# First attention of a two-layer decoder: the combine of the two softmax maps and the split of the maxima move between VectorE, ScalarE and GpSimd

## The edit

After the turned output stands in PSUM, ScalarE copies the 18 used columns of each 32 to a new SBUF tile `oc` (`copy_o`, after the exponentials of step 13, and of step 5 for the second half). VectorE only takes the reciprocals of the sums, from `oc`, one step later (`invert`). GpSimd multiplies them by the weights, scales `oc` in place, adds the two maps and adds the result to x, in each half instead of once for a batch. The split of the maxima moves from VectorE to GpSimd for the batches 1 to 7, in the order: split of half 0 of the next batch, combine of half 0, split of half 1, combine of half 1. TensorE waits for the copy (`o_copied`) where it waited for the scaling (`o_scaled`).

```diff
-        ov = sb("ov", [P, QUADS * TPB * ROWT, 2, HEADW_A], F32, attn0)
-        od = sb("od", [P, QUADS, TPB, ROWT, HEADW_A], F32, attn0)
+        oc = [sb(f"oc{i}", [P, 2 * TPB * ROWT, 2, VCOLS], F32, attn0) for i in range(2)]
+        od = [sb(f"od{i}", [P, 2, TPB, ROWT, HEADW_A], F32, attn0) for i in range(2)]
...
# GpSimd
+            def split_max(b, half):
+                pool.wait_ge(a_used, b * A_TILES + (half + 1) * (A_TILES // 2))
+                pool.wait_ge(m_turned, b * 2 + half - 1)
+                whole = nmax[half][:].rearrange("p t r g -> p t (r g)")
+                part = mpart[half][:].rearrange("p t m r g -> p t m (r g)")
+                c.link(nc.gpsimd.tensor_copy(part[:, :, 0, :], whole))
+                nc.gpsimd.tensor_tensor(part[:, :, 1, :], whole, part[:, :, 0, :], ALU.subtract).then_inc(m_split, 1)
+            def combine(b, half):
+                pool.wait_ge(o_inverted, b * 2 + half + 1)
+                r, turned = rs[half], oc[half][:, :, :, 0:HEADW_A]
+                c.link(nc.gpsimd.tensor_tensor(r[:], r[:], coef[:].unsqueeze(1).broadcast_to([P, 2 * TPB * ROWT, 2]), ALU.mult))
+                scaled = nc.gpsimd.tensor_tensor(turned, turned, r[:].unsqueeze(3).broadcast_to([P, 2 * TPB * ROWT, 2, HEADW_A]), ALU.mult)
+                scaled.then_inc(o_scaled, 1)
+                pool.wait_ge(o_scaled, b * 2 + half + 1)
+                c.link(nc.gpsimd.tensor_tensor(od[half][:].rearrange("p q t r w -> p (q t r) w"), oc[half][:, :, 0, 0:HEADW_A],
+                                               oc[half][:, :, 1, 0:HEADW_A], ALU.add))
+                xb = x[:, b * TPB:(b + 1) * TPB, :].rearrange("p t (r q w) -> p q t r w", r=ROWT, w=HEADW_A)
+                for q in range(2):
+                    last_add = nc.gpsimd.tensor_tensor(xb[:, 2 * half + q], xb[:, 2 * half + q], od[half][:, q], ALU.add)
+                last_add.then_inc(x_added, 1)
             def step(b, s, turn, first, last):
-                pool.wait_ge(o_scaled, (b + 1) * 2)
-                if not first:
-                    pool.wait_ge(x_added, b)
-                c.link(nc.gpsimd.tensor_tensor(od[:].rearrange("p q t r w -> p (q t r) w"), ov[:, :, 0, :], ov[:, :, 1, :], ALU.add))
-                xb = x[:, bass.ds(b * TPB, TPB), :].rearrange("p t (r q w) -> p q t r w", r=ROWT, w=HEADW_A)
-                for q in range(QUADS):
-                    last_add = nc.gpsimd.tensor_tensor(xb[:, q], xb[:, q], od[:, q], ALU.add)
-                last_add.then_inc(x_added, 1)
+                if not last:
+                    split_max(b + 1, 0)
+                combine(b, 0)
+                if not last:
+                    split_max(b + 1, 1)
+                combine(b, 1)
...
# TensorE, turn_max and times_v
-                    pe.wait_ge(o_scaled, ...)
+                    pe.wait_ge(o_copied, ...)
...
# ScalarE
+            def copy_o(b, half):
+                act.wait_ge(o_turned, b * 2 + half + 1)
+                if b > 0:
+                    act.wait_ge(x_added, b * 2 + half - 1)
+                nc.scalar.activation(oc[half][:].rearrange("p n u c -> p n (u c)"),
+                                     ps[:, BANK_O[half], :].rearrange("p (n c) -> p n c", c=P // ROWT)[:, :, 0:VPAIR], ACT.Copy).then_inc(o_copied, 1)
...
+                    if k == COMBINE_LAG:
+                        copy_o(b, 0)
+                    if k == COMBINE_LAG - B_TILES // 2 and not first:
+                        copy_o(b - 1, 1)
                     if k == SAVE_LAG:
                         save_o(b, 0)
...
# VectorE
-            def combine(b, half):
-                turned = ps[:, BANK_O[half], :].rearrange("p (n c) -> p n c", c=P // ROWT)
...
-                c.link(nc.vector.reciprocal(r[:], turned[:, :, HEADW_A:VPAIR:VCOLS]))
-                c.link(nc.vector.tensor_tensor(r[:], r[:], coef[:].unsqueeze(1).broadcast_to([P, 2 * TPB * ROWT, 2]), ALU.mult))
...
-                nc.vector.tensor_tensor(ov[:, rows], turned[...], r[:]..., ALU.mult).then_inc(o_scaled, 1)
+            def invert(b, half):
+                dve.wait_ge(o_copied, b * 2 + half + 1)
+                if b > 0:
+                    dve.wait_ge(o_scaled, b * 2 + half - 1)
+                nc.vector.reciprocal(rs[half][:], oc[half][:, :, :, HEADW_A]).then_inc(o_inverted, 1)
...
-                        if k == B_TILES // 2 - 1:
-                            split_max(b + 1, 0)
-                        if k == B_TILES - 1:
-                            split_max(b + 1, 1)
-                    if k == COMBINE_LAG:
-                        combine(b, 0)
-                    if k == COMBINE_LAG - B_TILES // 2 and not first:
-                        combine(b - 1, 1)
+                    if k == COMBINE_LAG + 1:
+                        invert(b, 0)
+                    if k == COMBINE_LAG + 1 - B_TILES // 2 and not first:
+                        invert(b - 1, 1)
```

More of the change, by code:

```diff
@@ L320, in build @@
         pv_done, o_saved = sem("pv_done"), sem("o_saved")
-        o_turned, o_scaled, x_added = sem("o_turned"), sem("o_scaled"), sem("x_added")
+        o_turned, o_copied, o_inverted, o_scaled, x_added = sem("o_turned"), sem("o_copied"), sem("o_inverted"), sem("o_scaled"), sem("x_added")
         m_split, m_turned, m_copied = sem("m_split"), sem("m_turned"), sem("m_copied")
@@ L729, in turn_max @@
                 if b > 1 or (b == 1 and half):
-                    pe.wait_ge(o_scaled, 2 * b - 2 + half)
+                    pe.wait_ge(o_copied, 2 * b - 2 + half)
                 pe.wait_ge(m_split, b * 2 + half + 1)
@@ L765, in times_v @@
                     if b * 2 + half >= 2:
-                        pe.wait_ge(o_scaled, b * 2 + half - 1)
+                        pe.wait_ge(o_copied, b * 2 + half - 1)
                     if half == 0:
@@ L1167, in _ @@
             save_o(BATCH - 1, 1)
+            copy_o(BATCH - 1, 1)
             load_table(ACT.Sqrt)
@@ L1348, in max_a @@
                 g, r = a // ROWT, HEAD_ORDER[a % ROWT]
+                if a % (A_TILES // 2) == 0 and b > 0:
+                    dve.wait_ge(m_split, 2 * b - 1 + a // (A_TILES // 2))
                 dve.wait_ge(a_full, b * A_TILES + (a + 1))
@@ L1360, in split_max @@
                 nc.vector.tensor_tensor(part[:, :, 1, :], whole, part[:, :, 0, :], ALU.subtract).then_inc(m_split, 1)
-            def combine(b, half):
-                turned = ps[:, BANK_O[half], :].rearrange("p (n c) -> p n c", c=P // ROWT)
[L1365 to L1368, removed]
-                    dve.wait_ge(o_scaled, b * 2 + half - 1)
-                dve.wait_ge(o_turned, b * 2 + half + 1)
-                c.link(nc.vector.reciprocal(r[:], turned[:, :, HEADW_A:VPAIR:VCOLS]))
-                c.link(nc.vector.tensor_tensor(r[:], r[:], coef[:].unsqueeze(1).broadcast_to([P, 2 * TPB * ROWT, 2]), ALU.mult))
-                rows = slice(2 * TPB * ROWT * half, 2 * TPB * ROWT * (half + 1))
-                nc.vector.tensor_tensor(ov[:, rows], turned[:, :, 0:VPAIR].rearrange("p n (u c) -> p n u c", u=2)[:, :, :, 0:HEADW_A],
-                                        r[:].unsqueeze(3).broadcast_to([P, 2 * TPB * ROWT, 2, HEADW_A]), ALU.mult).then_inc(o_scaled, 1)
+            def invert(b, half):
+                dve.wait_ge(o_copied, b * 2 + half + 1)
+                if b > 0:
+                    dve.wait_ge(o_scaled, b * 2 + half - 1)
+                nc.vector.reciprocal(rs[half][:], oc[half][:, :, :, HEADW_A]).then_inc(o_inverted, 1)
             for a in range(A_TILES):
@@ L1395, in step @@
                         max_a(b + 1, 2 * k + 1)
-                        if k == B_TILES // 2 - 1:
-                            split_max(b + 1, 0)
-                        if k == B_TILES - 1:
-                            split_max(b + 1, 1)
-                    if k == COMBINE_LAG:
-                        combine(b, 0)
-                    if k == COMBINE_LAG - B_TILES // 2 and not first:
-                        combine(b - 1, 1)
+                    if k == COMBINE_LAG + 1:
+                        invert(b, 0)
+                    if k == COMBINE_LAG + 1 - B_TILES // 2 and not first:
+                        invert(b - 1, 1)
                     if last and k < STATS_AT:
                         if k == 0:
-                            dve.wait_ge(x_added, BATCH - 2)
+                            dve.wait_ge(x_added, 2 * (BATCH - 2))
                         stats(x, range(TILES - 2 * TPB)[k::STATS_AT])
@@ L1411, in step @@
                         for t in (2 * k, 2 * k + 1):
-                            nc.vector.bn_stats(stat_c[:, t, :], cx[:, t, :])
+                            ctx_stats = nc.vector.bn_stats(stat_c[:, t, :], cx[:, t, :])
+                        if k == B_TILES // 2 - 1:
+                            c.mark(ctx_stats)
                     if last and k == B_TILES - 1:
@@ L1417, in step @@
                         var.then_inc(ctx_var, 1)
-                        dve.wait_ge(x_added, BATCH - 1)
```

(5 more changed lines are left out.)

## What the kernel has to compute

```python
# first of four blocks (the others: a mixture of experts, a second attention, a LoRA mixture)
# x, ctx: (8, 256, 128); 16 heads of width 8, each with two maps of width 4
q, k = (x_norm @ Wq.T), (ctx @ Wk.T)          # 32 maps of width 4
v = ctx @ Wv.T                                # 16 heads of width 8
att = softmax(q k^T * scale)                  # (8, 32, 256, 256)
att = att[:, :, 0] - lam * att[:, :, 1]       # per head: first map minus lam x second
x = x + tanh(g_xattn[0]) * (att @ v)
```

## Where the time went without the edit

| | before |
|---|---|
| median time, 3 runs | 608.02 us (607.58 to 610.06) |
| profiled execution, its own time | 611.53 us |
| its span | 609.5 us |
| TensorE busy | 518.9 us, 85% |
| VectorE busy | 442.7 us, 73% |
| ScalarE busy | 344.2 us, 56% |
| GpSimd busy | 206.9 us, 34% |
| VectorE max, L1350, x256 | 159.8 us, mean 685 ns |
| ScalarE exponential, L1146, x256 | 139.2 us, mean 597 ns |
| GpSimd add of the two maps, L625, 128x256, x8 | 5.8 us, mean 720 ns |

### Its profile

How to read it: one execution, slowest core, us unless ns; L and a number is a source line. 1 busy time by engine, 2 the same in 40 slices (tenths; PEclk the granted TensorE clock), 3 DMA queues, 4 the chain that set the end, 5 groups by cost and what they waited for, 6 DMA issues and landing times.

```text
span 609.5 us, 15694 instructions
## 1 busy us (share of the span) xinstructions
PE 518.9 (85%) x6530; PEld 330.6 (54%) x6530; DVE 442.7 (73%) x1006; ACT 344.2 (56%) x623; POOL 206.9 (34%) x171
## 2 busy tenths in 40 slices
PE   4575999999999986727985899999999999998694
PEld 2332233333332322627984478787877787887491
DVE  7586899999999982397756676667676767666534
ACT  2244687888888887310432675656575747564230
POOL 4189001101101111453000266455464646365041
PEclk9888699999999999556997999999999999999957
DMA  6313324263231000800000000000000000000002
GB/s 180 94 44 77 86 62 102 75 197 87 75 84 30 3 3 2 276 0 0 2 2 18 33 3 22 2 18 3 18 3 19 2 2 3 1 2 4 0 1 69
DMA packets 38654, 26.01 MB, mean 43 GB/s; under 512 B 5960, under 2 KB 35512, under 8 KB 38456
## 3 DMA queue, kind: packets, MB, share of 16 engines
q1 hardware_dynamic: 36672, 24.13, 14.3%
q10 hardware_dynamic: 1912, 0.89, 0.6%
HBM read 15.20 MB, written 7.34 MB: 37 GB/s over the span
## 4 chain that ended last, share of the span: by engine, by line
PE 57%; DVE 26%; ACT 9%; issue 4%; POOL 2%; ACTq 1%; DMA 1%; DVEq 0%; POOLq 0%
DVE nmax L1350 10%; PE ps L949 7%; PE ps L929 6%; PE ps L989 5%; ACT pexp L1146 4%; PE ps L722 4%; PE ps L775 3%; PE ps L935 3%; PE ps L752 3%; PE ps L967 2%; DVE onehot L1467 2%; PE ps L968 2%; PE ps L908 2%; PE ps L969 2%; PE ps L980 2%
## 5 line engine op out<-in xcount | busy, mean ns | idle before, releaser
L1350 DVE TENSOR_REDUCE nmax<-ps 128x2 f32<-128x512 f32 x256 | 159.8, 685 | 12.4 <-PE ps L722 10.7
L654 POOL TENSOR_TENSOR pclo<-pclip 128x1024 f16<-128x1024 f32 x64 | 123.9, 1936 | 115.4 <-DVE pclip L1562 115.4
L1146 ACT ACTIVATE pexp<-ps 128x512 f32<-128x512 f32 x256 | 139.2, 597 | 31.2 <-PE ps L752 28.1
L775 PE MATMUL ps<-pexp,vp 128*18 128x256 f32 x1024 | 81.5, 392 | 0.6 <-ACT mT L1089 0.4
L1562 DVE TENSOR_SCALAR pclip<-pclip 128x1024 f32<-128x1024 f32 x64 | 47.7, 746 | 46.4 <-ACT pclip L1249 46.0
L1249 ACT ACTIVATE pclip<-ps 128x1024 f32<-128x1024 f32 x64 | 65.6, 1025 | 15.8 <-PE ps L949 12.7
L967 PE MATMUL ps<-v,pclip 128*128 128x65 f16 x512 | 67.1, 193 | 3.1 <-DVE on L1534 3.1
L968 PE MATMUL ps<-v,pclip 128*128 128x64 f16 x512 | 67.3, 195 | 0.0
L970 PE MATMUL ps<-v,pclo 128*128 128x65 f16 x512 | 67.1, 193 | 0.0
L969 PE MATMUL ps<-v,pclo 128*128 128x64 f16 x512 | 67.0, 192 | 0.0
L722 PE MATMUL ps<-kaug,qaug 64*128 64x256 bf16 x512 | 52.5, 285 | 16.9 <-DVE nmax L1350 12.0
(11 more groups left out here) (237 smaller groups left out, 990.0 us busy)
## 6 DMA issues: line engine op xcount, KB each, us to landing
qk_dram<-parts SPq DMA_DIRECT2D x90, 64.0 KB, 2.1
qaug<-qk_dram SPq DMA_DIRECT2D x32, 96.0 KB
kaug<-qk_dram SPq DMA_DIRECT2D x30, 96.0 KB
w<-in_L_ffn_w SPq DMA_DIRECT2D x1, 2048.0 KB, 8.5
wkv<-in_L_xattn_Wkv SPq DMA_DIRECT2D x1, 1024.0 KB, 5.8
out<-x SPq DMA_DIRECT2D x4, 256.0 KB, 2.4
cx<-in_ctx SPq DMA_DIRECT2D x1, 896.0 KB, 7.8
tok_b<-latT SPq DMA_DIRECT2D x7, 128.0 KB, 2.0
```

The costliest lines, as they stand in the source:

```text
L654: nc.gpsimd.tensor_tensor(pclo[m % RING_B][:], pclip[m % RING_B][:], clip_hi_of(m), ALU.subtract).then_inc(s_low, 1)
L775: mm = nc.tensor.matmul(ps[P // ROWT * r:P // ROWT * r + VPAIR, BANK_O[half], at:at + SEQ], vp[:, first:first + VPAIR], pexp[(2 * g + r // ...
L1146: nc.scalar.activation(pexp[k % PRING][:, r], ps[:, head_bank(2 * (b * B_TILES + k) + r), :].rearrange("p (n t) -> p n t", n=TPB), ACT.Exp ...
L1350: nc.vector.tensor_reduce(nmax[g // HALF][:, :, r, g % HALF], ps[:, max_bank(b * A_TILES + a), :].rearrange("p (t n) -> p t n", t=TPB), AX ...
```

## Expected

The prediction took VectorE to bound the halves with maxima, with TensorE's loop next. Fourteen halves at 0.6 us gave 8.5 us, less 0.5 us given back; 608.0 less 8.0 gave 600.0 us, between 596.0 and 604.5.

## Timing with the edit

The kernel now needs 1.0% less time.

| | before | after |
|---|---|---|
| median time, 20 runs each | 610.09 us (607.58 to 612.16) | 604.11 us (600.42 to 609.48) |
| ratio of the times | | 0.9899, 95% interval 0.9879 to 0.9919 |
| profiled execution: its own time, span | 611.53, 609.5 us | 602.94, 601.2 us |
| one half-batch of the loop | 11.22 us | 10.69 to 10.77 us |
| first to last saved output (ScalarE, `oT`) | 78.0 to 239.0: 161.0 us | 75.9 to 230.7: 154.8 us |

The ratio is that of the means, without one run of the kernel after (609.48 us) that was in a slower state of the chip; it means 6.2 us of 610.1. The two profiled spans differ by more, 8.3 us. Of these, 6.2 us lie between the first and the last saved output, and 2.1 us before the first.

A forecast was written before the change was run, and what follows sets the result against it.

The forecast's parts named there:

- VectorE bounds the halves: Loop with maxima: VectorE has no gap in 11.22 us; without split and combine but the reciprocal, it needs about 10.25 us.
- TensorE's loop of about 10.35 us: Next limit in a half: eight TensorE steps of 1.21 us, 9.7 us, plus 0.66 us for turning the output.
- 10.6 us for a half: Half-batch time taken above TensorE's 10.35 us, since VectorE idles behind the output's turning and the two stall at different moments.
- 0.6 us times fourteen is 8.5 us: Gain summed over the loop: 0.6 us for each of the fourteen halves with maxima, 8.5 us in all.
- 0.5 us for the end: Given back at the end: copies in the last batch, without maxima, and one engine more in the last combine.
- ScalarE's copy fits where ScalarE idled 0.70 us: Behind the output's turning: the new copy, under the 0.60 us of a full-bank operation, costs little while maxima run.
- GpSimd's combine takes some 2.5 us: In each half on GpSimd: five operations, none over 0.72 us, some 2.5 us in all against 11 us.
- The way to a slower kernel: Half 1's split, late behind GpSimd's combine, delays TensorE: 2 us per batch, about 612 us; chance of slower 0.04.
- 600.0 us, between 596.0 and 604.5: Whole kernel: expected time and range from 608.0 us less 8.0 us; chance of faster 0.90, same 0.06.

## Looking back

### Why the prediction was right, and where it was off

The main cause of the measured 0.9899 (6.2 us of 610.1) is that VectorE set the pace of the first attention. In each half of a batch it did, beside sixteen maxima of some 9.95 us, 0.35 us of split (the maxima into two bf16 parts) and 0.95 us of combine (the output divided, weighted and scaled); the change left it 0.26 us of that, a reciprocal, and 0.50 us of waiting came up. A half fell from 11.22 us to between 10.69 and 10.77 us. With about as much work put back on VectorE, on a tile that nobody reads, and all else of the change kept, a half took 11.28 us and the kernel 611.67 us, ratio 1.0036: the gain goes with VectorE's time. TensorE's earlier release, the other thing that the change brings, is not it: the instructions that it releases had 0.0 us of idle time before them already in the kernel before.

- **VectorE bounds the halves; 0.35 us of split and 0.95 us of combine go, a reciprocal of at most 0.35 us stays.** Right. The reciprocal costs 0.26 us. The split alone moved to GpSimd gave 0.34 us a half, ratio 0.9925.
- **TensorE's loop of about 10.35 us comes next, and VectorE, no longer late, will idle behind the turning of the output.** Right in kind: 0.50 us of idle time stand in each half. The loop was taken 0.16 to 0.23 us too short. With the reciprocal left out, VectorE has only its 10.0 to 10.1 us of maxima, yet a half takes 10.51 to 10.58 us, TensorE waits for no maximum and, from 80 to 200 us, is busy for 119.15 of 120 us; this is the next limit. The forecast took eight plain steps and the turning of the output, and put nothing for the turning of the maxima and the step behind ScalarE's saving of the output, which took 1.30 and 1.35 us where plain steps took 1.20.
- **10.6 us for a half.** Undersized by 0.1 to 0.17 us. It was a sum of TensorE's loop and an allowance. What the trace shows is VectorE's own sum: 9.93 of maxima + 0.50 of gap + 0.26 of reciprocal = 10.69 us, and 0.08 us more where the maxima took that much longer. The reciprocal was put one step behind the gap. With it in the gap, and nothing else changed, a half took 10.51 to 10.57 us and the kernel 601.04 us, ratio 0.9862.
- **0.6 us times fourteen is 8.5 us, less 0.5 us for the end: 8.0 us.** Measured 6.2 us. Two terms were off, and a third made up for part of it. A half gave 0.49 us, not 0.6. Not all fourteen gave it: twelve intervals between saved outputs gave 5.9 us together, the next 0.34 us, and among the first maxima of the loop there were still three waits of 0.77 to 0.78 us for TensorE at its lower clock (0.50, in the profile of before), so that VectorE did not set the pace there. The 0.5 us for the last batch and the longer last combine did not show: the last two intervals took 9.49 and 6.40 us before, 9.50 and 6.40 us after, and from the last saved output to the first use of the finished x it was 4.5 us before (239.0 to 243.5) and 4.4 us after (230.7 to 235.1).
- **ScalarE's copy fits where ScalarE idled 0.70 us.** Right: it takes 0.42 us, and 0.40 us of waiting for TensorE still follow it.
- **GpSimd's combine takes some 2.5 us and the split behind it could be late.** It takes 2.1 us, and the split ends 1.2 us before TensorE needs it. The way to a slower kernel did not open.
- **600.0 us, between 596.0 and 604.5.** The median of 604.11 us is inside by only 0.4 us. About half of the 4.1 us by which it misses 600.0 is the starting point: the kernel before had a median of 608.02 us over three runs and of 610.09 us over twenty. The rest is the gain, 6 us where 8 were forecast.

What the prediction did not see is how much the place of the moved work matters. Half of the 0.95 us of combine had stood where VectorE would otherwise wait for TensorE. With the combine moved and the split left on VectorE, a half took 11.30 us, ratio 0.9984: nothing gained. Of the 0.95 us, 0.50 us turned into the wait, 0.26 us is the reciprocal, and 0.24 us went into the split, whose conversion then ran beside GpSimd's new add. With the reciprocal put one step earlier, into the wait, and so GpSimd's add ahead of the split, the same move took a half to 10.88 us, ratio 0.9930. The Trainium skill, page "SBUF — State Buffer", section "Who interferes with whom", says that VectorE and GpSimd share a port pair as an exclusive lock, that a copy or cast of VectorE can want it, and that `tensor_reduce` never does on this chip. The trace agrees on both: the conversion took 0.41 us beside GpSimd's add and 0.18 us with the add out of the way, and the maxima took 683 ns with GpSimd busy for 33.8 us of 150, as against 685 ns with 13.1 us.

### What to carry to other kernels

On a saturated engine, ask for each operation that is to be moved away whether it stands where that engine would otherwise wait for another: up to the length of that wait it is nearly free there, and what stands outside costs its full time. The wait need not be visible as long as the work covers it; here it came up, with 0.50 us, only when the combine was gone. Take the operations outside away first, and put what must stay inside: moving one reciprocal by a step was worth 0.2 us a half, 2.3 us from the first to the last saved output (154.8 to 152.5 us), with no work taken away. When work moves to GpSimd, look at which short conversions of VectorE it will then run beside.

### What the runs showed of the hardware

- A conversion of 128x32 from f32 to bf16 on VectorE took 0.18 us, and 0.41 us when it was due in the same 0.1 us as GpSimd's 128x128 add, which ran for 0.44 us; a subtraction of 128x32 from two SBUF tiles took 0.19 us, and 0.32 us in the kernel with VectorE filled up, where the same kind of add ran beside it. The same section of the Trainium skill, page "SBUF — State Buffer", names operations with two SBUF inputs among those that contend with GpSimd's reads. A pair does not cost VectorE time each time: with only the combine moved, the subtraction started together with GpSimd's first add into x and took 0.19 us as before, while those adds took 309 to 369 ns, against 316 to 322 ns with the subtraction out of their way. How the time is shared out within a pair was not tried.
- The times of one kernel spread by several microseconds from run to run (600.4 to 605.7 us for 17 of 20 runs of the kernel after). In the two profiles compared, the granted clock was at the lower of its two levels (0.50, 1.2 GHz) until about 71 us in one and about 67 us in the other, with TensorE busy for all of 65 to 67 us in both. A single pair of profiles thus showed 8.3 us where twenty runs of each showed 6.2 us.
